# Between the experts and the groups: the order of B's tap, of an expert's parts and of output products

## The edit

On TensorE, the first three parts of output tile 0 move ahead of x block 2, and those of tile 3 ahead of the B·C products. Of tile 3's last four parts one stays at the end of step 3, and three (nine products) come after step 4. On ScalarE the tap of B goes ahead of the last expert's high part, and in the fill's last step the tap and the first weight split go ahead of the decays. On VectorE the last expert's weighting and low part go between and behind the taps of B and C, and in step 4 of group 0 the silu of C goes ahead of the low part of the output weights. Tanh and gate of the last output tile come a step later.

```diff
@@ -557,10 +557,10 @@
                     product(pr[t][:, :], yT_hi[:, f, t * P:(t + 1) * P], yT_lo[:, f, t * P:(t + 1) * P],
                             wo_hi[:, f, :], wo_lo[:, f, :], f == 0, False)
 
-            def experts_last(t):
+            def experts_last(t, rows=range(3, NF)):
                 if t == 0:
                     pe.wait_ge(S["flo"], 2 * NF)
-                for f in range(3, NF):
+                for f in rows:
                     mm = product(pr[t][:, :], yT_hi[:, f, t * P:(t + 1) * P], yT_lo[:, f, t * P:(t + 1) * P],
                                  wo_hi[:, f, :], wo_lo[:, f, :], False, f == NF - 1)
                 mm.then_inc(S["fo"], 1)
@@ -768,17 +768,18 @@
             channel_block(-1, 1, ("x", 0))
             expert_weights(1, 6)
             channel_block(-1, 1, ("x", 1))
+            experts_first(0)
             channel_block(-1, 1, ("x", 2))
-            experts_first(0)
+            experts_first(3)
             bc_products(0, 0)
-            experts_first(3)
             for s in range(6, NJ):
                 step(-1, 1, s, False)
                 experts_first(s - 5)
             for s in range(4):
                 step(0, 0, s, False)
-                experts_last(s)
+                experts_last(s, range(3, NF if s < 3 else 4))
             step(0, 0, 4, False)
+            experts_last(3, range(4, NF))
             with nc.tensor.Fori(0, G - 1) as g:
                 for s in range(5, NJ):
                     step(g, 0, s)
@@ -835,7 +836,7 @@
                 nc.scalar.activation(yT_hi[:, e % NF, :], xc[:, e % 8, :], ACT.Copy).then_inc(S["fhi"], 1)
 
             def out_tanh(i):
-                act.wait_ge(S["fo"], i + 1)
+                act.wait_ge(S["fo"], i + 1 if i < 7 else NTT + 1)
                 if i >= 4:
                     act.wait_ge(s_gout[i - 4], 16)
                     dst, src = part[:, i - 4, :], pr[i - 4][:, :]
@@ -924,7 +925,6 @@
                 expert_hi(e)
             expert(13)
             expert_hi(12)
-            expert_hi(13)
 
             def split(g, half, s, i):
                 p = pieces(g, half, s)[i]
@@ -983,7 +983,7 @@
             def y_hi(g, half, j):
                 act.wait_ge(S["yg"], at(g, half, NJ, j + 1))
                 if isinstance(g, int) and g == half == 0 and 3 <= j < NF:
-                    act.wait_ge(S["fo"], NTT)
+                    act.wait_ge(S["fo"], NTT if j == 3 else NTT + 1)
                 act.wait_ge(S["o"], at(g, half, NJ, -4 if j < 4 else 0))
                 nc.scalar.activation(yT_hi[:, j, :], xc[:, j, :], ACT.Copy).then_inc(S["yhi"], 1)
 
@@ -998,6 +998,11 @@
                 mine = [b for b in blocks(g, half, s) if b[0] == "x"]
                 n = len(pieces(g, half, s))
                 i = 0
+                fill = isinstance(g, int) and g < 0
+                if fill and s == NJ - 1:
+                    tap(g, half, mine[0][1])
+                    split(g, half, s, 0)
+                    i = 1
                 if not mine or len(mine) < len(blocks(g, half, s)):
                     if n:
                         split(g, half, s, 0)
@@ -1016,11 +1021,13 @@
                     square(*before, NJ - 1)
                 if has_pair(g, half, s + 2):
                     drops(*pair(g, half, s + 2), 1)
-                if mine:
+                if mine and not (fill and s == NJ - 1):
                     tap(g, half, mine[0][1])
                 if i < n:
                     split(g, half, s, i)
                     i += 1
+                if fill and s == 4:
+                    expert_hi(13)
                 if has_pair(g, half, s + 2):
                     decays(*pair(g, half, s + 2))
                 if mine:
@@ -1037,8 +1044,10 @@
                 step(-1, 1, s, False)
             for s in range(4):
                 step(0, 0, s, False)
-                out_tanh(4 + s)
+                if s < 3:
+                    out_tanh(4 + s)
             step(0, 0, 4, False)
+            out_tanh(7)
             with nc.scalar.Fori(0, G - 1) as g:
                 for s in range(5, NJ):
                     step(g, 0, s)
@@ -1340,8 +1349,6 @@
                 expert_lo(e)
             expert_gated(13)
             expert_lo(12)
-            expert_weighted(13)
-            expert_lo(13)
 
 
             def conv_parameters(g):
@@ -1461,6 +1468,8 @@
                     block_weights(*pair(g, half, s + 1))
                 if mine:
                     taps(g, half, mine[0])
+                if isinstance(g, int) and g < 0 and s == 4:
+                    expert_weighted(13)
                 if s == 5 and not is_last(g, half):
                     mask_products(*following(g, half))
                 if has_pair(g, half, s + 1):
@@ -1469,6 +1478,8 @@
                     add_scan(g, half, s)
                 for m in mine[1:]:
                     taps(g, half, m)
+                if isinstance(g, int) and g < 0 and s == 4:
+                    expert_lo(13)
                 if s >= 1 and has_pair(g, half, s - 1):
                     y_lo(g, half, s - 1)
                 if s == 0 and with_out:
@@ -1477,12 +1488,16 @@
                     x_silu(*of_half(g, half, mine[0]), mine[0])
                 if with_out and s == 0 and half == 1:
                     mean_square(*before)
+                if not with_out and s == 4:
+                    for m in mine[1:]:
+                        x_silu(*of_half(g, half, m), m)
                 if not (isinstance(g, int) and g < 0):
                     split_out_lo(g, half, s)
                 if with_out and 2 <= s <= 5:
                     add_output(*before, s - 2)
-                for m in mine[1:]:
-                    x_silu(*of_half(g, half, m), m)
+                if with_out or s != 4:
+                    for m in mine[1:]:
+                        x_silu(*of_half(g, half, m), m)
 
 
             def finish(n):
@@ -1508,8 +1523,11 @@
                 step(-1, 1, s, False)
             for s in range(4):
                 step(0, 0, s, False)
-                gate_out(4 + s)
-            for s in range(4, 7):
+                if s < 3:
+                    gate_out(4 + s)
+            step(0, 0, 4, False)
+            gate_out(7)
+            for s in range(5, 7):
                 step(0, 0, s, False)
             with nc.vector.Fori(0, G - 1) as g:
                 step(g, 0, 7)
```

## The program it belongs to

```python
# experts (x is the normalized input, 1024 x 512)
h = silu(x @ g.T) * (x @ u.T)                     # 16 experts of 56 rows: 7 blocks of 128
out = einsum('bei,hei,be->bh', h, d_r, w)         # w: weights of the top two experts

# Mamba2 block
gate, xBC, dt = split(x @ in_proj_w.T)
x, B, C = split(silu(causal_conv(xBC, 4 taps) + conv_b))
scores = (C @ B.T) * Lmat                         # per group of 16 heads, chunks of 128
y = scores @ (x * dt) + (C @ carried_state) + x * D
yg = y * silu(gate)
s = (yg * rsqrt(mean of yg**2 over the group)) * norm_w @ out_proj_w.T

x = x + s * silu(out)
```

## The kernel as it stood

| | value |
|---|---|
| Time, median of 3 runs | 1608.88 us (1608.12 to 1609.1) |
| The profiled execution: its own time / its span | 1607.79 us / 1605.9 us |
| Granted TensorE clock, mean | 0.999 |
| TensorE busy | 1588.1 us, 99% of the span |
| VectorE busy | 1409.4 us, 88% |
| ScalarE busy | 1197.1 us, 75% |
| GpSimd busy | 960.3 us, 60% |
| TensorE's share of the chain that ended last | 85% (VectorE 7%, ScalarE 3%) |

### Profiler output for the unedited kernel

One profiled execution on the slowest core, in us unless ns is written; L12 is line 12 of the kernel. 1 busy time (PEld: TensorE's weight loads), 2 busy tenths in 40 slices (PEclk: granted clock), 3 DMA queues, 4 the chain that ended last, 5 costly groups with the idle time before them and its releaser, 6 DMA issues.

```text
span 1605.9 us, 28456 instructions
## 1 busy us (share of the span) xinstructions
PE 1588.1 (99%) x8478; PEld 1266.5 (79%) x8478; DVE 1409.4 (88%) x1654; ACT 1197.1 (75%) x2305; POOL 960.3 (60%) x596
## 2 busy tenths in 40 slices
PE   9999999999999999999999999999999999999998
PEld 6887777877778777877778777877778777877776
DVE  7726899889998899889998899889998899889987
ACT  4525978777887778777887778777887778778772
POOL 6522556656666656656666656656666656656563
PEclk9999999999999999999999999999999999999999
DMA  5234344334443344434443334334443344334432
GB/s 186 75 137 148 124 133 149 136 115 158 136 140 123 132 134 156 131 116 155 139 137 128 127 133 161 128 119 150 146 133 127 125 133 160 131 117 155 151 132 85
DMA packets 83831, 216.88 MB, mean 135 GB/s; under 512 B 10576, under 2 KB 12880, under 8 KB 83536
## 3 DMA queue, kind: packets, MB, share of 16 engines
q1 hardware_dynamic: 83376, 214.55, 39.6%
q10 hardware_dynamic: 288, 0.30, 0.1%
HBM read 209.83 MB, written 4.98 MB: 134 GB/s over the span
## 4 chain that ended last, share of the span: by engine, by line
PE 85%; DVE 7%; ACT 3%; issue 3%; POOL 1%; DMA 0%; ACTq 0%; SPq 0%; DVEq 0%; POOLq 0%
PE pj L454 15%; PE pj L456 15%; PE pj L455 15%; PE pr L454 9%; PE pr L455 8%; PE pr L456 8%; PE sc L699 7%; PE sc L703 3%; PE tb L688 3%; DVE conv L1368 2%; ACT decay L967 1%; DVE wo_lo L1432 1%; DVE decay L1396 1%; PE pr L677 1%; DVE xc L1382 1%
## 5 line engine op out<-in xcount | busy, mean ns | idle before, releaser
L1070 POOL TENSOR_TENSOR w_lo<-stg,w_hi 128x512 fp32r<-128x512 f32 x316 | 495.9, 1570 | 316.9 <-ACT w_hi L941 255.5
L454 PE MATMUL pj<-xT_hi,w_hi 128*128 128x512 f32 x1208 | 476.4, 394 | 6.3 <-DVE conv L1368 4.8
L456 PE MATMUL pj<-xT_hi,w_lo 128*128 128x512 f32 x1208 | 470.8, 390 | 0.0
L455 PE MATMUL pj<-xT_lo,w_hi 128*128 128x512 f32 x1208 | 470.4, 389 | 0.0
L1368 DVE SCALAR_TENSOR_TENSOR conv<-pj,par,conv 128x510 f32<-128x510 f32 (+2 forms) x480 | 357.7, 745 | 77.7 <-ACT conv L949 64.3
L967 ACT ACTIVATE decay<-decay,dtg 128x256 f32<-128x256 f32 (+1 forms) x1024 | 379.0, 442 | 0.0
L1107 POOL TENSOR_TENSOR xc<-xc,thg 128x512 f32<-128x512 f32 x128 | 203.2, 1587 | 188.7 <-DVE xc L1419 188.1
L1113 POOL TENSOR_TENSOR sqsum<-sqsum,sq 128x512 f32<-128x512 f32 x112 | 217.8, 1945 | 115.9 <-ACT sq L995 112.5
L454 PEld LDWEIGHTS pj<-xT_hi,w_hi 128*128 128x128 f32 x1208 | 226.7, 188 | 61.9 <-issue 6.5
L456 PEld LDWEIGHTS pj<-xT_hi,w_lo 128*128 128x128 f32 x1208 | 226.7, 188 | 48.1
L455 PEld LDWEIGHTS pj<-xT_lo,w_hi 128*128 128x128 f32 x1208 | 226.9, 188 | 45.4
(11 more groups left out here) (182 smaller groups left out, 1973.9 us busy)
## 6 DMA issues: line engine op xcount, KB each, us to landing
stg<-wstream SPq DMA_DIRECT2D x387, 256.0 KB, 2.7
decay<-cs_scr SPq DMA_DIRECT2D x128, 768.0 KB, 4.3
acc<-hid SPq DMA_DIRECT2D x8, 256.0 KB, 5.4
out<-acc SPq DMA_DIRECT2D x8, 256.0 KB, 2.0
dt_scr<-decay SPq DMA_DIRECT2D x1, 1024.0 KB, 6.6
gate_scr<-part SPq DMA_DIRECT2D x4, 256.0 KB, 2.0
dtg<-dt_scr SPq DMA_DIRECT2D x16, 64.0 KB, 4.0
stg<-hid SPq DMA_DIRECT2D x4, 256.0 KB, 4.7
```

The costliest lines, as they stand in the source:

```text
L454: nc.tensor.matmul(dst, hi_w, hi_x, start=first, stop=False)
L455: nc.tensor.matmul(dst, hi_w, lo_x, start=False, stop=False)
L456: return nc.tensor.matmul(dst, lo_w, hi_x, start=False, stop=last)
L1070: nc.gpsimd.tensor_tensor(w_dest(n, 1), stg[:, s % RING, :], f32(w_dest(n, 0)), ALU.subtract).then_inc(S["wl"], 1)
```

## Expected

The change acts once, between about 133 and 221 us; behind it TensorE limits the loop, 99% busy. Roughly 6.4 us of idle becomes 3.6, a gain of 2.8, less 0.3: 2.5 us, so 1606.4 us, range 1604.6 to 1608.2.

## Measured

Run time stayed within half a per cent, down by 0.28%.

| | before | after |
|---|---|---|
| Time, median of 10 runs each | 1609.09 us (1608.01 to 1613.42) | 1605.5 us (1604.53 to 1606.52) |
| Ratio | | 0.9972, 95% interval 0.9964 to 0.9981 |
| The profiled execution: time / span | 1607.79 / 1605.9 us | 1605.15 / 1603.2 us |

The kernel became faster by 0.28%, 3.6 us between the medians; the whole interval lies under 1, and its upper end, 0.9981, is a gain of 0.19%. The two profiled executions are only 1607.79 - 1605.15 = 2.64 us apart: that of before is shorter than any of its ten times and 1.30 us under their median, that of after 0.35 us under its median.

The account below looks back on a forecast made before the run.

Parts of the forecast that it names:

- likeliest case: Whole kernel: time within 0.2% (3.2 us) of before, chance 0.68; faster 0.28, slower 0.04.
- B's tap first fills or ends the 2.79 us wait: TensorE's first wait: convolution starts some 2 us earlier, nine products of tile 0 (2.0 us) fill the gap; no wait left.
- B and C are ready little earlier, 0.8 us of new wait: At the B·C products: B and C ready at 143.7 instead of 143.9 us; 0.8 us of new wait.
- ScalarE is 1.1 us ahead at the end of the fill: Second wait: tap 5 passes drops of 2.87 us; TensorE's net lead about 1.9 us, ScalarE only 1.1 us ahead.
- The second wait: TensorE's wait where tap 5 moves ahead of drops of 2.87 us; TensorE about 1.9 us ahead, ScalarE only 1.1.
- The nine products after step 4 fill part of the wait for VectorE, and TensorE waits 1.1 us in step 4 in return: Third wait: nine products (2.0 us) fill part; TensorE, some 4 us early at step 4, waits about 1.1 for gate's silu.
- C's silu passes a weight copy of 1.78 us and empties the 1.30 us wait: VectorE, last wait: C's silu goes ahead of a 1.78 us weight copy, emptying TensorE's 1.30 us wait at 220.84.
- 6.4 us of idle become 3.6, a gain of 2.8; 0.3 given back in the loop: Sum for TensorE's idle with small gaps: gain 2.8 us; VectorE's copy and gate may take 0.3 back in steps 5, 6.
- The rival named in the prediction: VectorE, without idle from 184 us, ends its chain unchanged; the copy behind C delays first scans: 1609.9 us; no chance given.

## Looking back

### Why the prediction was right or wrong

The prediction forecast 1606.4 us, within 0.2% of before as the likeliest outcome; measured were 1605.5 us, 0.28% faster. The direction was right; its likeliest case, within 0.2%, was not.

The main cause of the measured outcome is that VectorE's chain, helped by ScalarE's, reaches the silu of C in step 4 of group 0 sooner: TensorE's products of B and C, which wait for it in both kernels, moved from 220.84 to 217.80 us, 2.83 us after what lay ahead of the change is taken off. It is not, in the main, that products were moved into TensorE's waits. With all of TensorE's products back at their old places and only the orders of ScalarE and VectorE changed the kernel took 1606.2 us, and 2.26 of the 2.83 us were there; the moves are worth the other 0.57 us in the trace, 0.7 us of the 3.6 between the medians.

Point by point:

- *B's tap first fills or ends the 2.79 us wait.* Right: no wait is left at x block 2, and the convolution starts 2.05 us sooner (134.30 instead of 136.56 us, less 0.21). The reading that the nine products fill the gap was beside the point: with the new tap order and no filler the wait is 0.74 us. TensorE then waits 1.49 us at the B and C products, and is 0.53 us later at the end of the fill.
- *B and C are ready little earlier, 0.8 us of new wait.* Right in kind, 0.44 us in size (B and C were used at 143.26 us, where 143.7 was expected).
- *ScalarE is 1.1 us ahead at the end of the fill.* Somewhat low: at the first gate silu of group 0 VectorE leads by 1.36 us, 0.83 of it without any moved product. The second wait, at x block 6, stayed (0.70 us before, 0.74 after).
- *The nine products after step 4 fill part of the wait for VectorE, and TensorE waits 1.1 us in step 4 in return.* The exchange was seen (0.83 us), but the gain was put on the products. With the last tile's products, tanh and gate all as before the B and C products came only 0.48 us later, and with all moved products back but the gate left late, the delay did not grow behind the fill: the 0.6 us gate out of VectorE's chain pays, the 2.0 us of products do not.
- *C's silu passes a weight copy of 1.78 us and empties the 1.30 us wait.* Mis-sized. From the gate silu of step 4 to the end of C's silu VectorE took 12.82 us before and 12.36 after, 0.46 us less, and 0.70 us of wait stayed; the swap was not tried alone, and its size is read from these rows. The copy is not 1.78 us long by itself: it took 0.74 us after the swap, and the pair of silus 2.38 us instead of 0.68 each. GpSimd's low part of a weight ran at 217.74 to 219.56 us before and at 215.78 to 217.12 after, across whichever of them stood there. The Trainium skill, *SBUF — State Buffer*, section "Who interferes with whom", says that the pair of ports that VectorE and GpSimd share is an exclusive lock, and that a VectorE instruction with two inputs in SBUF contends for it with a GpSimd instruction that reads SBUF. The trace agrees: the copy that began at 218.33 us ended at 220.11, 0.55 us after GpSimd's, and after the change the second of the two silus ended at 217.67, again 0.55 us after GpSimd's.
- *6.4 us of idle become 3.6, a gain of 2.8; 0.3 given back in the loop.* From 133 to 225 us TensorE idles for 5.6 us before and 3.0 after, so both figures are too high, and the terms given do not add up to 3.6. The difference is near what the traces show: 2.83 us at the B and C products, 2.44 us at TensorE's last product. That is luck in part: the products' fillings were valued too high, VectorE's shorter chain too low, and the errors cancelled.

The step behind the wrong likeliest case is the last one, the subtraction of 2.5 us from the median of before with a term missing. The prediction read the trace of before as what that kernel always does, though the traced execution took 1607.79 us, 1.30 us under the median of ten, and its list of waits had no price for what a wait does to TensorE's clock. In a second trace the unchanged kernel had, behind the same 2.79 us wait, 3 us at half of the granted clock, was 1.32 us later by the silu of C and took 1611.26 us. The changed kernel has no wait over 0.83 us there, a granted clock of 1.00 and a scatter of 2.0 us instead of 5.4. The Trainium skill, *TensorE: Matmul & The Clock Gate*, section "HAM oscillation — how this bites in real kernels", describes a kernel in which waits for DMA of about 3 to 5 us put TensorE back to the slow clock in every pass. The traces here agree that the clock falls with a wait, but shorter ones sufficed and not each time: there is a dip in three of the four traced executions that had a wait of 1.87 to 2.79 us unfilled, and in none of the four where the longest wait of this stretch was 1.49 us or less.

The two first traces differ by 2.64 us, so 0.95 us of the medians' difference is in neither. The clock is about half of that or a little more: 21 of 46 executions of the kernel before have a mean clock under 0.999, as the traces with a dip have, and none of 10 of the changed kernel; without those 21 the median of before is 0.4 to 0.7 us lower. Filling the 2.79 us wait of the kernel before with products of no use moved its median by 0.5 us, a difference within its interval. The rest, some 0.3 to 0.5 us of the medians and 2 us of the second trace's delay, is scatter that arises in the loop, and its cause stays open. With 2.5 us forecast and the bound of 0.2% at 3.2 us, 0.7 us more of gain was enough to make the likeliest case the wrong one; the interval's upper end, 0.9981, lies just short of that bound.

The rival named in the prediction, that VectorE would end the same chain at the same time whatever TensorE does, named the right engine. With the first parts moved on TensorE and nothing else, the traced execution brought VectorE's first gate silu 0.70 us ahead and then lost more than that to the clock; the median, 1608.12 us beside 1610.03 for the kernel before, has an interval that includes no change. The rival failed because the change also shortened VectorE's chain. Its other half, that the copy pushed behind C's silu delays the loop, is there in a small size: of 2.83 us 0.39 are lost by TensorE's last product.

### What to carry to other kernels

When an engine waits, follow the chain of waits back from the end of the stretch before giving a move of its own work a value: where the chain lies on another engine, filling one wait mostly moves it to the next place, and what pays is each instruction taken out of the other engine's chain (here 0.6 us for a gate of 0.6 us, but 0.46 us for a swap that looked like 1.78). A duration on VectorE that is more than twice that of its like, 1.78 against 0.68 us, is to be read with GpSimd's timeline beside it, since the excess stays at its time and not with the instruction. And take more than one trace of the kernel before where its runs scatter by more than the change is worth, and set the traced execution's own time and mean clock beside those of the others.

### What the hardware showed that I had not expected

TensorE's granted clock fell to its lower level after a single wait in a stretch that was otherwise full: after 1.90 and 1.87 us idle in two kernels (0.43 us from product to product instead of 0.23, for about 3.4 us), and after 2.79 us in one execution of the unchanged kernel. The same 2.79 us wait in another execution left the clock at 1.00, and by the mean clocks there is a dip in 21 of 46 executions with that wait and in 4 of 21 with the waits of 1.87 to 1.90 us. Such a dip cost 1.3 us at the place where VectorE catches the difference, although TensorE waits for VectorE before and behind it: the late products delayed ScalarE and VectorE in turn.

A VectorE instruction became longer by just the time for which a GpSimd instruction that had begun first ran on beside it. The same multiplication of the decays in step 2 of group 0 took 2.00, 2.41 and 2.68 us in three kernels (changed, before, and the fill's orders as before), and GpSimd's running sum ran for the first 0.39, 0.80 and 1.07 us of it: 1.61 us and the overlap each time. Where VectorE began first, it kept its length: at 157.26 us in the changed kernel it took 1.75 us, as where GpSimd is idle, and GpSimd's low part of a weight, begun within it, took 2.14 us instead of 1.30.
